# Keys and values of a cross-attention: unrolled loop with deeper rings, running maximum of the values, rescaling moved to GpSimd, final scaling shared by two engines

## The edit

The context gets four buffers, the keys and their scales three, the turned context two sets and the three parts two. The loops are written out. TensorE turns the next chunks before it projects a step, and turns the keys of two steps back; ScalarE's splitting and copying are interleaved to match. The multiplication by the scale after rounding goes from VectorE to GpSimd. A running maximum of the values (a reduction over two chunks and a maximum, each step) replaces the one reduction at the end. Of the final scaling of the values GpSimd does 20 chunks of 51; all rounding stays on VectorE.

```diff
+CX_RING = 4
+K_RING = 3
+V_POOL = 20
...
-        cx = [sb(f"cx{i}", [P, PAIR, D]) for i in range(2)]
-        cxT = [sb(f"cxT{i}", [P, KD, P]) for i in range(PAIR)]
-        k = [sb(f"k{i}", [P, PAIR, NH, HD]) for i in range(2)]
+        cx = [sb(f"cx{i}", [P, PAIR, D]) for i in range(CX_RING)]
+        cxT = [[sb(f"cxT{i}_{c}", [P, KD, P]) for c in range(PAIR)] for i in range(2)]
+        k = [sb(f"kq{i}", [P, PAIR, NH, HD]) for i in range(K_RING)]
+        sk = [sb(f"k_s{i}", [P, PAIR, NH]) for i in range(K_RING)]
...
-        k3 = sb("k3", [P, PAIR, NH, PARTS, HD], BF16)
+        k3 = [sb(f"k3_{i}", [P, PAIR, NH, PARTS, HD], BF16) for i in range(2)]
...
         def _(pe):
...
+            turn(0)
             pe.wait_ge(w_in, 32)
...
+            for i in range(LAST + 3):
+                if i + 1 <= LAST:
+                    turn(i + 1)
+                if i <= LAST:
+                    project(i)
+                if i >= 2:
+                    turn_keys(i - 2)
...
         def _(act):
...
+            keep_turned(0)
+            for i in range(LAST + 3):
+                if i + 1 <= LAST:
+                    keep_turned(i + 1)
                 for half in range(2):
+                    if 1 <= i <= LAST + 1:
+                        part(i - 1, half)
+                    if i >= 2:
+                        keep_keys(i - 2, half)
...
         def _(dve):
...
                 at(2)
                 nc.vector.tensor_reduce(a, kk, AX_X, ALU.max, apply_absolute_value=True).then_inc(done, 1)
+                dve.wait_ge(v_ready, PAIR * i + n)
+                dve.wait_ge(v_seen, 2 * i + 1)
+                nc.vector.tensor_reduce(vstep[0:rows], Vf[0:rows, PAIR * i:PAIR * i + n, :].rearrange("p c d -> p d c"), AX_X,
+                                        ALU.max, apply_absolute_value=True).then_inc(v_seen, 1)
                 at(3)
                 nc.vector.tensor_scalar(s, a, 1.0 / 127.0, 1e-8, ALU.mult, ALU.max).then_inc(done, 1)
+                dve.wait_ge(v_seen, 2 * i + 2)
+                nc.vector.tensor_tensor(vmax[0:rows], vmax[0:rows], vstep[0:rows], ALU.max).then_inc(v_seen, 1)
...
-                at(7)
-                nc.vector.tensor_tensor(kk, kk, wide(s), ALU.mult).then_inc(done, 1)
...
-            nc.vector.tensor_reduce(vmax[:], Vf[:, 0:FULL, :].rearrange("p c d -> p d c"), AX_X, ALU.max,
-                                    apply_absolute_value=True).then_inc(v_seen, 1)
...
+            split = FULL - V_POOL
+            nc.vector.tensor_tensor(Vf[:, 0:split, :], Vf[:, 0:split, :], rsv[:].unsqueeze(1).broadcast_to([P, split, D]),
+                                    ALU.mult).then_inc(vq_step, 1)
...
+            for r, c0, c1 in ((P, 0, split), (REST, FULL, CH), (P, split, FULL)):
+                if c0 == split:
+                    dve.wait_ge(vp_step, 1)
...
         def _(pool):
...
+                pool.wait_ge(done, before + 7)
+                nc.gpsimd.tensor_tensor(kk, kk, sk[i % K_RING][0:rows, 0:n].unsqueeze(3).broadcast_to([rows, n, NH, HD]),
+                                        ALU.mult).then_inc(done, 1)
...
+            pool.wait_ge(v_seen, 2 * LAST + 3)
             nc.gpsimd.partition_all_reduce(amv[:], vmax[:], P, bass.bass_isa.ReduceOp.max).then_inc(vred, 1)
+            pool.wait_ge(vq_step, 1)
+            nc.gpsimd.tensor_tensor(Vf[:, FULL - V_POOL:FULL, :], Vf[:, FULL - V_POOL:FULL, :],
+                                    rsv[:].unsqueeze(1).broadcast_to([P, V_POOL, D]), ALU.mult).then_inc(vp_step, 1)
```

More of the change, by code:

```diff
@@ L1409, in phase_keys_values @@
         w_in, identb_ready = sem("wkv_in"), sem("kv_identb_ready")
-        cx_in = [sem(f"cx_in{i}") for i in range(2)]
+        cx_in = [sem(f"cx_in{i}") for i in range(CX_RING)]
         cx_full = [sem(f"cx_full{i}") for i in range(PAIR)]
@@ L1413, in phase_keys_values, with rows_of, chunks_of, step_of @@
         kv_full = [sem(f"kv_full{i}") for i in range(PAIR)]
-        k_step = [sem(f"k_step{i}") for i in range(2)]
-        v_seen = sem("v_seen")
-        v_ready = sem("v_ready")
+        k_step = [sem(f"k_step{i}") for i in range(K_RING)]
+        v_ready, v_seen = sem("v_ready"), sem("v_seen")
         kT_full, kT_read = sem("kT_full"), sem("kT_read")
         k_out = [sem(f"k_out{i}") for i in range(2)]
-        vq_step, vred, sv_full, sv_done = sem("vq_step"), sem("v_reduced"), sem("sv_full"), sem("sv_done")
+        vq_step, vp_step = sem("vq_step"), sem("vp_step")
+        vred, sv_full, sv_done = sem("v_reduced"), sem("sv_full"), sem("sv_done")
         block = ctx.enter_context(nc.Block())
         Q_STEPS = 12
+        LAST = STEPS
         ctx_rows = dram["ctx"].rearrange("b s d -> (b s) d")
         k_rows = k_dram.rearrange("(a r) k -> r a k", r=2 * KR)
[L1426 to L1436, removed]
+        def rows_of(i):
+            return P if i < LAST else REST
+        def chunks_of(i):
+            return PAIR if i < LAST else 1
+        def step_of(i, step):
+            return k_step[i % K_RING], Q_STEPS * (i // K_RING) + step
         @block.sync
@@ L1441, in _ @@
             sp.dma_start(bkv[:], dram["bkv"].partition_broadcast(P)).then_inc(w_in, 16)
[L1443 to L1453, removed]
-                sp.wait_ge(kT_read, 2 * i + 2)
-                sp.dma_start(k_rows[:, :, bass.ds(i * (PAIR * P), PAIR * P)], kT[par][:]).then_inc(k_out[par], 16)
@@ L1457, in body @@
[L1457 to L1473, removed]
+            def load(i):
+                ring = i % CX_RING
+                if i >= CX_RING:
+                    sp.wait_ge(cx_full[PAIR - 1], i - CX_RING + 1)
+                if i < LAST:
+                    source = ctx_rows[i * PAIR * P:(i + 1) * PAIR * P, :].rearrange("(c p) d -> p c d", p=P)
+                    sp.dma_start(cx[ring][:], source).then_inc(cx_in[ring], 16)
+                else:
+                    sp.dma_start(cx[ring][0:REST, 0, :], ctx_rows[FULL * P:KEYS, :]).then_inc(cx_in[ring], 16)
@@ new lines, in store @@
+            def store(i):
+                sp.wait_ge(kT_read, 2 * i + 2)
+                first = i * PAIR * P
+                n = PAIR * P if i < LAST else REST
+                sp.dma_start(k_rows[:, :, first:first + n], kT[i % 2][:, :, 0:n]).then_inc(k_out[i % 2], 16)
+            for i in range(CX_RING):
+                load(i)
+            for i in range(LAST + 1):
+                if i + CX_RING <= LAST:
+                    load(i + CX_RING)
+                store(i)
+            for par in range(2):
+                sp.wait_ge(k_out[par], 16 * ((LAST + 2 - par) // 2))
@@ L1477, in _ @@
             pe.wait_ge(identb_ready, 1)
[L1479 to L1494, removed]
@@ L1496, in turn_keys, with turn @@
-            def turn_keys(i, par, before, rows=None):
-                for half in range(2):
[L1499 to L1503, removed]
+            def turn(i):
+                rows = rows_of(i)
+                pe.wait_ge(cx_in[i % CX_RING], 16 * (i // CX_RING + 1))
+                for c in range(chunks_of(i)):
+                    reach(pe, cxT_ready[c], i)
+                    for kk in range(KD):
+                        last = nc.tensor.transpose(cx_ps[c][:, kk, 0:rows], cx[i % CX_RING][0:rows, c, kk * P:(kk + 1) * P],
+                                                   ident[0:rows, 0:rows])
+                    last.then_inc(cx_full[c], 1)
@@ new lines, in project @@
+            def project(i):
+                rows = rows_of(i)
+                for c in range(chunks_of(i)):
+                    pe.wait_ge(cxT_ready[c], i + 1)
+                    reach(pe, v_ready, PAIR * i - PAIR + c + 1)
+                    for kk in range(KD):
+                        last = nc.tensor.matmul(kv_ps[c][0:rows, :], cxT[i % 2][c][:, kk, 0:rows], wkv[:, kk, :],
+                                                start=(kk == 0), stop=(kk == KD - 1))
+                    last.then_inc(kv_full[c], 1)
@@ L1504, in turn_keys @@
+            def turn_keys(i):
+                rows = rows_of(i)
+                pe.wait_ge(*step_of(i, Q_STEPS))
+                for half in range(2):
+                    reach(pe, kT_read, 2 * (i - 1) + half + 1)
+                    for c in range(chunks_of(i)):
                         for a in range(NH // 4):
                             pair = half * (NH // 4) + a
-                            src = k3[0:n, c, 2 * pair:2 * pair + 2].rearrange("p h a d -> p (h a d)")
-                            last = nc.tensor.transpose(kT_ps[half][0:2 * KR, a, c * P:c * P + n], src,
-                                                       identb[0:n, 0:n])
+                            src = k3[i % 2][0:rows, c, 2 * pair:2 * pair + 2].rearrange("p h a d -> p (h a d)")
+                            last = nc.tensor.transpose(kT_ps[half][0:2 * KR, a, c * P:c * P + rows], src,
+                                                       identb[0:rows, 0:rows])
@@ L1539, in _ @@
         def _(act):
[L1540 to L1551, removed]
@@ L1553, in keep_keys @@
```

(90 more changed lines are left out.)

40 lines of the change are left out of this document (10 added, 30 removed).

## What the kernel has to compute

```python
def _fq_sym(x, axis):
    s = jnp.max(jnp.abs(x), axis=axis, keepdims=True) / 127.0
    s = jnp.maximum(s, 1e-08)
    q = jnp.clip(jnp.round(x / s), -127.0, 127.0) * s
    return x + jax.lax.stop_gradient(q - x)

kv = (cond @ Wkv + bkv).reshape(1, -1, 2, H, hd)      # H = hd = 16
k, v = (kv[:, :, 0], kv[:, :, 1])
k = _fq_sym(jnp.transpose(k, (0, 2, 1, 3)), axis=-1)   # one scale for each key and head
v = _fq_sym(jnp.transpose(v, (0, 2, 1, 3)), axis=2)    # one scale for each column, over all 6404 rows
```

## The kernel as it stood

| | |
|---|---|
| median of 3 runs | 3094.02 us (3093.08 to 3094.87) |
| the profiled execution | 3102.2 us, its span 3100.4 us |
| busy in the span | PE 85%, DVE 73%, ACT 61%, POOL 20% |
| first load of the phase issued | 1499.81 us |
| first load of the next phase issued | 1757.06 us |

### Profiler output for the unedited kernel

How to read it: one execution, slowest core, us unless ns; L and a number is a source line. 1 busy time by engine, 2 the same in 40 slices (tenths; PEclk the granted TensorE clock), 3 DMA queues, 4 the chain that set the end, 5 groups by cost and what they waited for, 6 DMA issues and landing times. The chain is left out here.

```text
span 3100.4 us, 62019 instructions
## 1 busy us (share of the span) xinstructions
PE 2620.7 (85%) x20526; PEld 1805.6 (58%) x20526; DVE 2274.2 (73%) x4470; ACT 1903.9 (61%) x4303; POOL 609.1 (20%) x937
## 2 busy tenths in 40 slices
PE   4898888999888899898667278998898889899877
PEld 3777777777777788778433234444444444444444
DVE  4566666666666666666455889998898989999856
ACT  3555444554544454553344169998898889899922
POOL 1434432344344333433122000000000000000000
PEclk9999999999999999999899589999999999999989
DMA  2000010000100000010133069999999999999910
GB/s 47 7 21 22 21 22 20 20 8 18 22 21 22 21 18 20 6 26 6 47 84 81 16 120 192 193 197 188 181 202 179 198 181 210 189 196 196 196 48 12
DMA packets 931968, 269.47 MB, mean 87 GB/s; under 512 B 885300, under 2 KB 924984, under 8 KB 930872
## 3 DMA queue, kind: packets, MB, share of 16 engines
q1 hardware_dynamic: 931640, 265.23, 43.1%
HBM read 43.76 MB, written 15.08 MB: 19 GB/s over the span
## 5 line engine op out<-in xcount | busy, mean ns | idle before, releaser
L1940 DVE TENSOR_REDUCE gmax<-a_ps 128x1 f32<-128x512 f32 (+1 forms) x1664 | 1003.6, 661 | 74.0 <-PE a_ps L1837 71.3
L1915 ACT ACTIVATE prob<-e_ps,bias,a_sq 128x1024 int16<-128x1024 f32 (+1 forms) x896 | 982.3, 1098 | 85.8 <-PE e_ps L1847 85.0
L1837 PE MATMUL a_ps<-K,Q 128*128 128x512 bf16 (+1 forms) x1664 | 572.3, 382 | 16.4 <-DMA a_sq<-sq_all 14.0
L1847 PE MATMUL e_ps<-K,Q 128*128 128x512 bf16 (+1 forms) x1664 | 510.0, 383 | 83.2 <-ACT prob L1915 47.9
L907 DVE SCALAR_TENSOR_TENSOR conv<-raw,cw,conv 128x1024 f32<-128x1024 f32 x192 | 316.8, 1651 | 70.5 <-ACT conv L735 66.0
L1847 PEld LDWEIGHTS e_ps<-K,Q 128*128 128x128 bf16 x1664 | 137.2, 99 | 289.4 <-ACT prob L1915 201.4
L1863 PEld LDWEIGHTS o_ps<-V,pT 128*128 128x128 f16 (+1 forms) x6528 | 227.9, 96 | 121.6 <-issue 33.6
L1863 PE MATMUL o_ps<-V,pT 128*128 128x16 bf16 (+1 forms) x6528 | 233.0, 170 | 34.5 <-DMA pT<-prob 33.8
L1837 PEld LDWEIGHTS a_ps<-K,Q 128*128 128x128 bf16 x1664 | 153.5, 98 | 167.9 <-DVE gmax L1940 43.7
L441 PE MATMUL pj<-xnT,wk 128*128 128x512 f32 x512 | 236.0, 604 | 10.9 <-DMA wk<-in_L_attn_W_qkvz 10.7
L734 ACT COPY raw<-pj 128x512 f32<-128x512 f32 x128 | 74.8, 585 | 230.6 <-PE pj L441 230.6
(11 more groups left out here) (244 smaller groups left out, 4680.0 us busy)
## 6 DMA issues: line engine op xcount, KB each, us to landing
wk<-in_L_attn_W_qkvz SPq DMA_DIRECT2D x16, 768.0 KB, 4.7
K<-k_parts SPq DMA_DIRECT2D x16, 600.4 KB, 6.8
k_parts<-k3T SPq DMA_DIRECT2D x25, 384.0 KB, 4.2
cx<-in_ctx SPq DMA_DIRECT2D x25, 256.0 KB, 3.8
pT<-prob SPq DMA_TRANSPOSE x384, 3.9
wo<-in_L_attn_W_out SPq DMA_DIRECT2D x16, 256.0 KB, 4.9
lane_n_dram<-NT SPq DMA_DIRECT2D x256, 8.0 KB, 2.0
V<-Vq SPq DMA_DIRECT2D x16, 204.0 KB, 7.3
```

Source lines behind the costliest of these rows:

```text
L1837: nc.tensor.matmul(a_ps[(i % UNITS + k) % ARING][:, 0:ga(k).stop - ga(k).start], Q[hp][:, t * P:(t + 1) * P], K[hp][:, ga(k)], start=True, ...
L1847: last = nc.tensor.matmul(e_ps[(i + k) % 2][:, s - lo:e - lo], Q[hp][:, t * P:(t + 1) * P], K[hp][:, s:e], start=True, stop=True)
L1915: nc.scalar.activation(prob[parity(i)][:, ge(k)], e_ps[(i + k) % 2][:, 0:ge(k).stop - ge(k).start], ACT.Exp, bias=bias[parity(i)][:, 0:1], ...
L1940: nc.vector.tensor_reduce(gmax[parity(i)][:, k:k + 1], a_ps[(i % UNITS + k) % ARING][:, 0:ga(k).stop - ga(k).start], AX_X, ALU.max).then_i ...
```

## On the chip

New time over old: 0.9873, so faster.

The changed kernel took 3050.04 us (median of 4 runs, 3041.52 to 3056.98) against 3093.55 us (4 runs, 3073.43 to 3094.87): a ratio of 0.9873, 95% interval 0.9826 to 0.9921. It is 43.5 us faster, not 70, and lies 2 us above the range of the forecast.

What follows compares the result with a forecast made beforehand. No engine bounded the loop before, only waiting around a ring; once open, the busiest engine should set the step. Gains of 51 + 16 + 3 = 70 us gave 3024 us, range 3005 to 3048.

Steps and rivals of the forecast that it cites:

- the steps: Loop of keys and values: 25 steps fall from 7.84 to 5.8 us each, 51 us less.
- the reduction at the end: After the loop: the 21.56 us reduction goes, but GpSimd ends some 5 us after VectorE, so 16 us less.
- the shared scaling: Final scaling of values: 13.81 us becomes about 8.5 on VectorE, GpSimd needs about 11.5, rounding may wait; 3 us gained.
- the ring of loads and stores: In the loop: context load waits for the store ahead, that for the keys' chain; four buffers and later key turning open it.
- Moving the rescaling to GpSimd: In each step: VectorE loses a multiplication of about 0.7 us; GpSimd's chain takes 4.7 us, with handoffs about 5.1.
- The rival named in the forecast: In the loop: mutual holding and late code fetch make a step 8.7 us, about 3097 us in all; no separate chance.

## Review

### Why the prediction was wrong

The forecast was 3024 us, 70 us less, as a sum of 51 us in the steps, 16 us in the reduction at the end and 3 us in the shared scaling. The measured time is 3050.04 us, 43.5 us less. The phase of keys and values itself fell by 50.5 us, 20 us short of the sum: 8.5 us of this in the shared scaling, 6 us in the steps, 4 us in the reduction at the end and 1.4 us before the first step. The rest of the miss, some 7 us here and 13 us in the later traces, lies outside the phase. So the main cause of the miss is that VectorE and GpSimd take turns where the forecast let them work side by side: with the shared scaling put back on VectorE alone, the stretch from the scaling to the next phase fell from 26.6 to 21.1 us.

The main cause of the gain is the deeper pipeline with its new order and written-out loops: with these alone, and the other three parts taken back, a step fell from 7.84 to 5.81 us and the phase from 257 to 209 us, while the whole change has 204 to 207 us. That much was forecast rightly; that a step came so near to the forecast 5.8 us was in part luck, since the ring of loads and stores was not open, as the first point shows.

- **Steps, 51 us forecast, 45 us measured.** A step was to take 5.8 us and took 6.03 us. The forecast said that four context buffers open the ring in which a load waits for a store. They did so only in part: the load is still issued behind a store, and TensorE waited 22.7 us for it in 135 us. It also said that VectorE needs 5.0 us and that GpSimd holds up its rounding. The multiplication is held up too: by the reciprocal it went from 692 to 1189 ns, the rounding from 463 to 654 ns, at the same shapes. Issuing the loads earlier alone gave 5.67 us, with VectorE busy 98.8% of the time; giving VectorE one operand from PSUM alone gave 5.78 us; both gave 4.82 us, where TensorE is busy throughout and VectorE 98.6%. Neither was the one limit; they stood one behind the other. TensorE's granted clock was 0.98 in the mean of 1520 to 1620 us, 0.90 before; what part of the shorter step this gave was not separated.
- **Moving the rescaling to GpSimd.** The forecast counted 0.7 us less on VectorE for it. With the multiplication back on VectorE the step was 5.90 us and the phase 202.4 us, so the move gained nothing: VectorE was busy 95.8% of the time with the multiplication and 86.2% without, and TensorE waited for the context loads about as long in both (18.6 and 20.8 us of 120), so the step stayed.
- **Reduction at the end, 16 us forecast, 12.2 us measured.** The forecast had 5 us for the steps that GpSimd finishes behind VectorE, and nothing for what GpSimd needs before the reduction itself. GpSimd's work was done at 1673.03, and its reduction over the partitions began only at 1678.82, after 5.8 us in which it waited for no other engine; the trace shows two instructions that configure GpSimd (MODIFY_POOL_CONFIG) issued for it at 1673.0. In the kernel before they were issued at 1715.2 and the reduction began at 1732.69, so this time lay beside VectorE's reduction of 21.56 us. With the maximum taken by TensorE's transposes the scaling began 6.4 us after the last step in place of 17.3 us. The Trainium skill, GPSIMD Engine Reference, Instruction dispatch, gives about 6 us for the first call after new code is loaded on GpSimd, with no instruction in the profile. The 5.79 us here agree, though the profile does not say that code was loaded in them.
- **Shared scaling, 3 us gain forecast, 5.5 us loss measured.** This is the step that failed: it let the two engines multiply side by side, and had only the rounding wait. They took turns. The stretch from the scaling's start to the next phase went from 21.1 to 26.6 us; with all chunks on VectorE it was 21.1 us again. With the maximum taken by TensorE, so that GpSimd had an operation to run 1.8 us after the scaling began, it was 27.4 us, GpSimd's 0.66 us operation standing 7.0 us behind VectorE's and VectorE's 0.4 us operation 11.8 us behind GpSimd's. When VectorE read its scale from PSUM, 14 chunks on GpSimd ran beside 36 on VectorE and the stretch was 18.5 us. The Trainium skill, SBUF — State Buffer, SBUF: two separate sides, has this rule: VectorE's operations in a two-port mode, or with two SBUF inputs against a GpSimd operation that reads SBUF, and GpSimd's operations share one pair of ports, and the first holds it for the whole instruction. The traces agree that one waits for the whole of the other; which goes first they do not show cleanly, as VectorE's operation of 11.8 us stands in the profile from 1670.43 and the GpSimd operation that it waited for from 1670.99.
- **First step.** It begins 1.4 us later in the phase (12.1 us after the first load in place of 10.8). TensorE turns eight blocks before its first projection, in 2.3 us, where it turned four in 1.1 us, and its first context arrives 0.6 us later. The forecast left this out.
- **Outside the phase.** The four terms measured make 45.1 + 12.2 - 5.5 - 1.4 = 50.4 us, the phase's 50.5 us. The whole kernel gained 37 to 43.5 us. In four traces each the unchanged attention took 1144.2 us in the mean before and 1153.9 us after the change; the forecast had taken it as fixed. TensorE's weight loads there idle 27.6 to 33.6 us with no visible cause before and 43.2 to 46.3 us after, but these idle times do not account for the attention of every kernel tried. Why is open.

The rival named in the forecast, that the engines hold each other and written-out code comes late until a step takes 8.7 us, was in its first half right in kind and wrong in size: the hold-up adds 0.7 us to VectorE's operations in a step, where the rival needed 2.9 us above the forecast step, and taking it away alone shortened the step by 0.16 us. The late code was not tested.

### What to carry to other kernels

Before counting work moved from VectorE to GpSimd as saved, ask whether VectorE's operations beside it have two inputs in SBUF, or are of the fast kind with one, as the rounding is here: both waited for GpSimd. With one operand (a scale, a maximum, the product to be rounded) in PSUM the two engines ran side by side, which with earlier loads brought the step here from 5.94 to 4.82 us. More buffers open a ring only if the load is not queued behind a store that comes late; look at what stands ahead of it on the issuing engine. When a long operation is removed, ask what ran hidden beside it, as the 5.8 us of GpSimd's preparation did.

### What the runs showed of the hardware that was not expected

- A VectorE operation of 32 elements a partition (the scale) also waits for GpSimd: 614 ns in place of 181 ns, when its input lies in SBUF; with the input in PSUM it took 181 ns beside a busy GpSimd.
- Reading its input from PSUM makes the rounding slower: 691 ns in place of 0.43 us for 128 x 512. That is less than with the wait where the loads came early (1261 ns), but more than in the changed kernel itself (654 ns in the mean).
- After GpSimd's reduction over the partitions its next ordinary operation was late again: the scale was ready at 1682.01, the multiplication began at 1687.58, 5.6 us later, with no cause in the profile (4.7 to 5.6 us in the four traces of the changed kernel). The way to the reduction and back so cost GpSimd some 11 us, of which the first 5.8 us lay on the path.
- Identical code took 1140 to 1156 us in the attention from one trace to another, with nearly the same granted clock (0.96 to 0.97). A gain of under some 15 us in one phase, 0.5% of the kernel, can't be read from the whole time here; the phase's own time in the trace shows it.
